# Mixture-of-experts FFN: stationary weights in the first two expert layers, feature-major activations, tiles of 256 slots

**Profiler page.** How to read it: one execution, slowest core, us unless ns; L and a number is a source line. 1 busy time by engine, 2 the same in 40 slices (tenths; PEclk the granted TensorE clock), 3 DMA queues, 4 the chain that set the end, 5 groups by cost and what they waited for, 6 DMA issues and landing times.

```text
span 612.0 us, 15052 instructions
## 1 busy us (share of the span) xinstructions
PE 532.8 (87%) x3171; PEld 449.3 (73%) x3172; DVE 359.9 (59%) x591; ACT 200.2 (33%) x416; POOL 291.7 (48%) x384
## 2 busy tenths in 40 slices
PE   7945779999999999999999999999999999943072
PEld 5415658888888888888888888888888888832051
DVE  4789936555555554555555455555545554559984
ACT  6705314323312342342224222331432121264072
POOL 2154736645643465465336633663564333325900
PEclk9976879999999999999999999999999999996568
DMA  8920056312311132132113311111111267139026
GB/s 268 429 87 0 1 201 211 106 43 87 118 53 43 61 110 77 57 117 83 43 34 103 111 43 34 41 36 43 34 43 34 87 208 237 42 105 336 0 72 203
DMA packets 36400, 61.84 MB, mean 101 GB/s; under 512 B 4288, under 2 KB 25152, under 8 KB 35744
## 3 DMA queue, kind: packets, MB, share of 16 engines
q1 hardware_dynamic: 28864, 37.79, 19.3%
q0 software_dynamic: 6672, 18.23, 9.3%
q10 hardware_dynamic: 848, 5.64, 2.3%
HBM read 48.53 MB, written 13.11 MB: 101 GB/s over the span
## 4 chain that ended last, share of the span: by engine, by line
PE 76%; DVE 13%; issue 3%; POOL 3%; DMA 3%; POOLq 1%; ACT 1%; DVEq 0%; SPq 0%; ACTq 0%
PE bank L1090 20%; PE bank L1092 20%; PE bank L1091 20%; PE bank L1097 12%; DVE slot L943 4%; PE bank L1010 2%; DVE amax L948 2%; PE bank L1028 1%; DMA out<-stage 1%; DVE slot L818 1%; POOL slot L459 1%; DVE stage L978 1%; DMA slot<-in_x 1%; DVE slot L828 1%; POOL ring L449 1%
## 5 line engine op out<-in xcount | busy, mean ns | idle before, releaser
L500 POOL DMA_INDIRECT pair_rows<-y,put_now x68 | 68.5, 1007 | 126.5 <-DVE y L925 101.7
L1090 PE MATMUL bank<-ring,h1T_rest 128*128 x272 | 112.6, 414 | 0.4 <-issue 0.4
L1092 PE MATMUL bank<-ring,h1T_rounded 128*128 x272 | 107.6, 396 | 0.0
L1091 PE MATMUL bank<-ring,h1T_rounded 128*128 x272 | 107.4, 395 | 0.0
L915 DVE TENSOR_TENSOR h<-bank,b_b 128x512 f32<-128x512 f32 x68 | 47.0, 692 | 93.6 <-PE bank L1092 93.6
L449 POOL TENSOR_TENSOR ring<-stage,ring (+1 forms) x64 | 80.8, 1283 | 41.3 <-ACT ring L565 25.6
L488 POOL DMA_INDIRECT rows<-in_x,take_now x71 | 70.9, 999 | 61.8 <-POOL take_now L485 58.2
L619 ACT ACTIVATE h1T_rounded<-bank 128x512 fp32r<-128x512 f32 x68 | 40.9, 601 | 168.0 <-PE bank L1097 168.0
L902 DVE TENSOR_TENSOR h<-bank,b_b 128x512 f32<-128x512 f32 x68 | 47.1, 692 | 65.4 <-PE bank L1092 63.4
L1090 PE MATMUL bank<-ring,h2T_rest 128*128 x272 | 82.2, 302 | 1.6 <-DVE h2T_rest L890 1.6
L1097 PE MATMUL bank<-ident,h 128*128 128x128 f32 x544 | 81.9, 273 | 0.5 <-DVE h L902 0.5
(11 more groups left out here) (185 smaller groups left out, 844.8 us busy)
## 6 DMA issues: line engine op xcount, KB each, us to landing
stage<-in_w SPq DMA_DIRECT2D x48, 256.0 KB, 2.8
slot<-pair_rows SPq DMA_DIRECT2D x8, 1024.0 KB, 5.8
slot<-in_x SPq DMA_DIRECT2D x8, 512.0 KB, 6.5
stage<-in_w SPq DMA_DIRECT2D x2, 2048.0 KB, 10.2
b_b<-in_b ACTq DMA_DIRECT2D x2, 2048.0 KB, 12.6
slot<-in_x SPq DMA_DIRECT2D x4, 1024.0 KB, 11.2
out<-stage SPq DMA_DIRECT2D x8, 512.0 KB, 3.1
rows<-in_x,take_now POOLq DMA_INDIRECT x71
```

Of the source, the lines that this page charges most:

```text
L500: nc.gpsimd.indirect_dma_start(pair_rows, bass.IndirectOffsetOnAxis(ap=put_now[b][:, 0:1].bitcast(U32), axis=0), y[b][:, :], None).then_in ...
L1090: PE.matmul(psum[:, 0:width], part[1], rounded, start=(k == 0), stop=False)
L1091: PE.matmul(psum[:, 0:width], part[0], rest, start=False, stop=False)
L1092: last = PE.matmul(psum[:, 0:width], part[0], rounded, start=False, stop=(k == chunks - 1))
```

**Starting point.**

| | before |
|---|---|
| Time, median of 3 (us) | 614.11 |
| Profiled execution: span (us) | 612.0 |
| TensorE busy, share of the span | 532.8 us, 87% |
| TensorE weight loads | 449.3 us, 73% |
| VectorE / ScalarE / GpSimd busy | 359.9 / 200.2 / 291.7 us |
| Tiles (bias adds of the first layer) | 68 |
| Chain that ended last | PE 76%, DVE 13%, issue 3%, POOL 3%, DMA 3% |

**Task.**

```
xn = rms_w * x * rsqrt(mean(x*x) + 1e-6)
gate = xn @ wg_W + wg_b + (cond @ gg_W + gg_b)
topk_w, topk_i = top_k(softmax(gate), 2)
h1 = relu(x @ W1[e] + b1[e])            # 256 -> 512
h2 = relu(h1 @ W2[e] + b2[e])           # 512 -> 512
out_e = h2 @ W3[e] + b3[e]              # 512 -> 256
y = sum over the two experts of topk_w * out_e
out = x + (clip(round(y / i_scale)) @ sign_quantized(weight).T) * w_scale * i_scale + bias
```

**Modification.** The first two layers take a 128x128 block of weights as the stationary operand and stream the activations, which are kept with features on the partitions, 256 slots at a time. The products so come out feature-major: the transposes of h1 and h2 go, and the bias becomes a column that ScalarE adds with the relu, in place in PSUM, before it rounds. VectorE forms the rests. The third layer still streams its weights, once for each half of the tile. A tile is 256 slots, and every expert has at least two. The ring of three experts becomes two fixed sides, chosen by the parity of the tile, and each expert's weights are written into both; the rounding stays on ScalarE and the rest of the weights moves from GpSimd to VectorE. At most eight chunks are prepared in a turn, for the next tile's side. TensorE's turn is layer 1 of a tile, the transposes of the next tile's rows, layer 3 of the tile before, and layer 2 of the tile.

```diff
-    NT = (2 * T + E * (P - 1)) // P
-    NT += NT % 2
-    FULL = 2 * T // P // 2
+    TW = 2 * P
+    FULL = 2 * T // TW
+    NT = FULL + 2 * (E - 2)
+    NU = 2 * NT
...
-        RING = 3
         SLOT = 2 * WE
+        FILL = 2 * EC
         ring_at = (nc.sbuf_base + 31) // 32 * 32
-        ring = sb("ring", [P, RING * SLOT], F32R)
+        ring = sb("ring", [P, 2 * SLOT], F32R)
+        room = [sb(f"room{n}", [P, SLOT]) for n in range(2)]
         stage = sb("stage", [P, 2 * WE])
         slots = [nc.alloc_sbuf_tensor_at(f"slot{n}", [P, SLOT], F32, offset=ring_at + n * SLOT * 4)
-                 for n in range(RING)]
+                 for n in range(2)] + room
...
-        xt = [sb(f"xt_{n}", [P, H], F32R) for n in ("rounded", "rest")]
-        h1 = sb("h1", [P, M])
-        h2 = sb("h2", [P, M])
-        h1T = [[sb(f"h1T{b}_{n}", [P, M], F32R) for n in ("rounded", "rest")] for b in range(2)]
-        h2T = [[sb(f"h2T{b}_{n}", [P, M], F32R) for n in ("rounded", "rest")] for b in range(2)]
+        xt = [sb(f"xt_{n}", [P, HK * TW], F32R) for n in ("rounded", "rest")]
+        h1T = [sb(f"h1T_{n}", [P, MK * TW], F32R) for n in ("rounded", "rest")]
+        h2T = [sb(f"h2T_{n}", [P, MK * TW], F32R) for n in ("rounded", "rest")]
...
-        p_l1, p_l2, p_l3, p_t0, p_t1, p_t2 = bank[:6]
+        p_l1, p_l2, p_l3, p_t0 = bank[0:2], bank[2:4], bank[4], bank[5]
...
+        def raw_chunk(piece):
+            at = piece % (2 * FILL) // FILL * WE + piece % EC * CH
+            return stage[:, bass.ds(at, CH)]
...
+            with sp.Fori(1, E // 2) as turn:
+                for slot in range(2):
+                    sp.wait_ge(chunks_done, turn * 2 * FILL + (slot - 1) * FILL)
+                    load_expert(2 * turn + slot, slot)
+                    sp.wait_ge(expert_in[slot], 16 * turn + 16)
+                    sp.sem_inc(raw_ready, FILL)
...
+            def hidden(tile, n, e, psum, bias, done, biased, dst, ready):
+                i = tile + n
+                for b in range(2):
+                    act.wait_ge(done, 2 * i + b + 1)
+                    for m in range(2):
+                        part = psum[b][:, m * TW:(m + 1) * TW]
+                        last = nc.scalar.activation(part, part, ACT.Relu, bias=bias[:, bass.ds(e * MK + (2 * b + m), 1)])
+                    last.then_inc(biased, 1)
+                    act.wait_ge(biased, 2 * i + b + 1)
+                    nc.scalar.activation(dst[:, b * 2 * TW:(b + 1) * 2 * TW], psum[b][:, :], ACT.Copy).then_inc(ready, 1)
+            def fill_some(tile, n):
+                i = tile + n
+                done = act.value_load(pace_i[0:1, bass.ds(i, 1)], min_val=EC, max_val=FILL * E)
+                goal = act.value_load(pace_i[0:1, bass.ds(i + 1, 1)], min_val=EC, max_val=FILL * E)
+                with act.If(done < goal):
+                    if later(tile, n, 1):
+                        act.wait_ge(l3_done, i)
+                    with act.Fori(done, goal) as piece:
+                        act.wait_ge(raw_ready, piece + 1)
+                        round_chunk(piece, 1 - n % 2)
+            def turn(tile, n, last=False):
+                if not last:
+                    e = expert(tile, n)
+                    hidden(tile, n, e, p_l1, b1_col, l1_done, h1_biased, h1T[0], h1T_rounded)
+                    fill_some(tile, n)
+                    e = expert(tile, n)
+                    hidden(tile, n, e, p_l2, b2_col, l2_done, h2_biased, h2T[0], h2T_rounded)
...
-            step(V.tensor_scalar(n_tiles[:, :], n_tiles[:, :], 1.0, None, ALU.max))
+            step(V.tensor_scalar(n_tiles[:, :], n_tiles[:, :], 2.0, None, ALU.max))
...
+            step(V.tensor_scalar(pace[:, :], pace[:, :], 1.0, 2.0, ALU.add, ALU.min))
+            step(V.tensor_scalar(pace[:, :], pace[:, :], float(EC), None, ALU.mult))
+            V.memset(pace_i[:, NT:NT + 1], FILL * E)
+            step(V.scalar_tensor_tensor(pace_i[:, 0:NT], tile_x[:, :], float(FILL), pace[:, :], ALU.mult, ALU.add))
...
+            def rest_of_hidden(tile, n, psum, rounded, dst, ready):
+                i = tile + n
+                for b in range(2):
+                    col = slice(b * 2 * TW, (b + 1) * 2 * TW)
+                    dve.wait_ge(rounded, 2 * i + b + 1)
+                    V.tensor_tensor(dst[1][:, col], psum[b][:, :], dst[0][:, col].bitcast(F32),
+                                    ALU.subtract).then_inc(ready, 1)
+            def split(piece, side):
+                at = side * SLOT + piece % EC * (2 * CH)
+                V.tensor_tensor(ring[:, bass.ds(at + CH, CH)], raw_chunk(piece), ring[:, bass.ds(at, CH)].bitcast(F32),
+                                ALU.subtract).then_inc(chunks_done, 1)
+            def split_some(tile, n):
+                i = tile + n
+                done = dve.value_load(pace_i[0:1, bass.ds(i, 1)], min_val=EC, max_val=FILL * E)
+                goal = dve.value_load(pace_i[0:1, bass.ds(i + 1, 1)], min_val=EC, max_val=FILL * E)
+                with dve.If(done < goal):
+                    with dve.Fori(done, goal) as piece:
+                        dve.wait_ge(chunks_rounded, piece + 1)
+                        split(piece, 1 - n % 2)
+            def features(tile, n):
+                dve.wait_ge(t0_done, tile + n + 1)
+                V.tensor_copy(xt[0][:, :], p_t0[:, :]).then_inc(xt_rounded, 1)
+                dve.wait_ge(xt_rounded, tile + n + 1)
+                V.tensor_tensor(xt[1][:, :], p_t0[:, :], xt[0][:, :].bitcast(F32), ALU.subtract).then_inc(xt_ready, 1)
+            def results(tile, n):
+                i = tile + n
+                e = dve.value_load(tile_e[0:1, bass.ds(i, 1)], min_val=0, max_val=E - 1)
+                dve.wait_ge(l3_done, i + 1)
+                if later(tile, n, 1):
+                    for h in range(2):
+                        dve.wait_ge(scattered[h], 16 * i)
+                V.tensor_tensor(y_both[:, :].rearrange("p (h o) -> p h o", h=2),
+                                p_l3[:, :].rearrange("p (h o) -> p h o", h=2),
+                                b3_b[:, bass.ds(e * H, H)].unsqueeze(1).to_broadcast([P, 2, H]),
+                                ALU.add).then_inc(y_ready, 1)
+            def turn(tile, n, last=False):
+                if not last:
+                    rest_of_hidden(tile, n, p_l1, h1T_rounded, h1T, h1T_ready)
+                    features(tile, n + 1)
+                if later(tile, n, 1):
+                    results(tile, n - 1)
+                if not last:
+                    split_some(tile, n)
+                    rest_of_hidden(tile, n, p_l2, h2T_rounded, h2T, h2T_ready)
+                if isinstance(tile, int):
+                    weights_of_pairs(2 * n)
+                    weights_of_pairs(2 * n + 1)
...
-            def product(psum, lhs, chunks, width, e, first, done):
-                slot_at = e % RING * SLOT
-                for k in range(chunks):
-                    at = 2 * CH * (first + k * width // CH) + k * width % CH
-                    rounded = ring[:, bass.ds(slot_at + at, width)]
-                    rest = ring[:, bass.ds(slot_at + (at + CH), width)]
-                    part = [t[:, k * P:(k + 1) * P] for t in lhs]
-                    PE.matmul(psum[:, 0:width], part[1], rounded, start=(k == 0), stop=False)
-                    PE.matmul(psum[:, 0:width], part[0], rest, start=False, stop=False)
-                    last = PE.matmul(psum[:, 0:width], part[0], rounded, start=False, stop=(k == chunks - 1))
-                last.then_inc(done, 1)
-            def transposes(psum, src, chunks, done):
-                for k in range(chunks):
-                    last = PE.transpose(psum[:, k * P:(k + 1) * P], src[:, k * P:(k + 1) * P], ident[:, :])
-                last.then_inc(done, 1)
...
+            def weights(side, first, k, width, col, cols):
+                at = side * SLOT + (2 * CH * (first + k * width // CH) + k * width % CH + col)
+                return ring[:, bass.ds(at, cols)], ring[:, bass.ds(at + CH, cols)]
+            def layer(psum, side, first, chunks, src, done):
+                for m in range(MK):
+                    dst = psum[m // 2][:, m % 2 * TW:(m % 2 + 1) * TW]
+                    for k in range(chunks):
+                        part = src[0][:, k * TW:(k + 1) * TW]
+                        rounded, rest = weights(side, first, k, M, m * P, P)
+                        PE.matmul(dst, rounded, part, start=(k == 0), stop=False)
+                        PE.matmul(dst, rest, part, start=False, stop=False)
+                    for k in range(chunks):
+                        rounded, _ = weights(side, first, k, M, m * P, P)
+                        last = PE.matmul(dst, rounded, src[1][:, k * TW:(k + 1) * TW], start=False, stop=(k == chunks - 1))
+                    if m % 2:
+                        last.then_inc(done, 1)
+            def transpose_rows(tile, n):
+                for h in range(2):
```

(220 more changed lines are left out.)

168 lines of the change are left out of this document (31 added, 137 removed).

**Predicted.** It took TensorE, never idle and at full clock, to set the expert stage's pace. 614 - 28 (tiles) + 20 (fill stalls) + 3 (tables, last tile) = 609, less a little for overlapping fills: 606 us, between 586 and 626.

**Outcome.** Slower: a run takes 11.3% more time than it did.

| | before | after |
|---|---|---|
| Time, median of 4 (us) | 614.50 | 684.49 (682.40 to 685.18) |
| Ratio of the times, 95% interval | | 1.1133 (1.1105 to 1.1162) |
| Span of the profiled execution (us) | 612.0 | 680.7 |
| First layer-1 matmul to end of the last layer 3 (us) | 81.25 to 544.8: 463.6 | 84.45 to 613.7: 529.2 |
| From there to the end (us) | 67.2 | 67.0 |

The kernel became 11% slower. The prologue is 3.2 us longer, the end is the same, and 66 us of the 69 us by which the profiled executions differ lie in the expert stage. The tiles are counted from the bias-relu passes of ScalarE, 280 at eight a tile.

A forecast was written before the change was run, and what follows sets the result against it.

The forecast's parts named there:

- The sum for TensorE's own work: Expert stage: 100 matmul steps x 0.119 = 11.9 us per 256-slot tile against 13.4 us for two old tiles.
- 36 tiles: Expert stage: likeliest count of 256-slot tiles, between 34 and 38, giving 428 us, 28 us less.
- layer 3 and the transposes barely cover the bias, relu and rounding of layer 1: Each turn: 3.3 us of TensorE work covers ScalarE's about 3 us for both halves and VectorE's 0.69 us more, barely.
- The step that failed: About 15 filling turns: ScalarE rounds eight chunks from 6.2 us, VectorE follows; stall about 1.3 us each, 20 us in all.
- The small term: Wider routing tables and a longer last tile: some 3 us more.
- The slower path that the prediction named: ScalarE's chain misses cover by 0.5 us every turn, fills by 2 us: 18 us more, near 622; slower overall 0.27.

**Why the prediction was wrong.**

It forecast 606 us, faster; the kernel took 684.49 us against 614.50 us, ratio 1.1133 (1.1105 to 1.1162).

The main cause: in the 15 turns that write an expert's weights into a side, TensorE waited 69.7 us in all for VectorE, which formed the rests of the weights in a loop over a register, behind two register loads. With those eight subtractions written out and the loads moved to the start of the turn, and nothing else touched, the kernel took 604.34 us, and TensorE's wait was 17.8 us.

The sum for TensorE's own work was right. The prediction put a tile of 256 slots at 11.9 us, against 13.4 us for two old tiles; a turn that neither fills a side nor follows one that does took 11.85 us. It counted on 36 tiles, and there were 35, which is 12 us in its favour, by luck. It also said that layer 3 and the transposes barely cover the bias, relu and rounding of layer 1; in turns without a fill they did.

The step that failed is "VectorE follows, and the next layer 1 starts near 13.2 us, a stall of about 1.3 us, 20 us in all". In one such turn, read from the trace, the next layer 1 started 17.2 us after the one before, with a stall of 5.25 us. The prediction named no price for a subtraction; with the rounding begun 6.2 us into the turn and 0.60 us for the first chunk, its 13.2 us leave VectorE 6.4 us for eight, 0.80 us each. The 4.0 us that were missing have three parts, all on VectorE:

- It was not free. It ended its bias of the results 8.2 us into the turn, 1.4 us after the 6.8 us at which the prediction would have it start.
- Nothing was allowed for the start of the loop: 1.60 us passed between that bias and the first subtraction, with two register loads of 0.30 us in it.
- In the loop a subtraction came every 0.95 us, 7.35 us for eight, 1.0 us more than the prediction left for them; written out, eight took 4.90 us. Writing them out, with fixed addresses in place of addresses in registers, by itself brought 684.49 us down to 621.82 us (one run); which of the two weighs more was not tried. Moving the loads to the turn's start as well took off another 17.5 us.

ScalarE was late too, but hid behind VectorE: it began to round 6.9 us into the turn and took 5.5 us for eight chunks, where the prediction had 6.2 and 4.8 us.

The prediction also had no price for the clock, which it took as full throughout. After the stall of 5.3 us the granted clock was 0.50, the 1.2 GHz level, for the first 3.2 us of layer 1, and a matmul came every 0.21 us instead of every 0.119 us; after the next stall, of 4.5 us, it was 0.50 for over 5 us, and that turn, with no fill of its own, took 14.43 us. With TensorE kept busy on stand-in matmuls during the stall the clock stayed at 1.00 and the time fell by 22.4 us to 662.06 us, though layer 1 still had to wait for VectorE. Behind the stalls of 1.3 us that the two edits on VectorE left, the clock stayed at 1.00. The Trainium skill, "TensorE: Matmul & The Clock Gate", Part 1, tells of the same two levels and says that the slow one is the default, which activity releases; the trace agrees, with 0.50 behind the stall and 1.00 behind the stand-ins.

On control flow, the Trainium skill, "Advanced Engine Details and Errata", section "Control Flow Timing", gives about 108 ns for a compare-and-branch. Here VectorE's 120 in the loop of the subtractions have a median of 56 ns, so the measurement decides; the branch is the smaller part, beside three address computations of 99 ns (median) for each subtraction.

So the loss can be added up from the turns, as an estimate. 35 turns of 11.85 us are 41 us less than the 456 us of before, and the stalls are 70 us more. The 14 turns behind a stall of 4.5 us or more ran another 1.6 to 2.8 us longer each, 31 us in all, which is put down to the lower clock behind the stalls; the run with stand-in matmuls gave back 22.4 us. The longer prologue, the first turn and the last tile make some 8 us. That is 68 us, beside the 69 us by which the profiled executions differ.

The small term, 3 us for wider routing tables and a longer last tile, was too small by about that much again: the prologue grew by 3.2 us, and the first turn and the last tile cost some 5 us more beyond the steady turns than they did before.

The slower path that the prediction named, ScalarE missing its cover in every turn, did not come about: turns without a fill kept 11.85 us unless they followed a stall. Its price does not add up either: 0.5 us in each of 36 turns is 18 us before any fill, and 606 us with 18 us more is 624 us, not 622.

With the eight subtractions written out and the loads moved, a filling turn took 13.4 us with a stall of 1.3 us, close to the prediction's 13.2 and 1.3 us, but by another way: VectorE started later than it allowed and subtracted faster. That this kernel's 604.34 us lie so near the forecast 606 us also owes 12 us to the one tile fewer. With VectorE's subtractions left out altogether the kernel took 605.39 us (one run), so forming the rests that way costs no more than leaving them out. It was the loop, the loads ahead of it and the clock behind the stalls that turned a gain of 1.4% (604.34 us against 613.34 us of the kernel before in the same series) into a loss of 11%.

**What to carry to other kernels.**

When work moves to another engine into a loop over a register, price the step from start to start with its address arithmetic and branch, not by the duration of the operation, and price the register loads ahead of it; if the trip count is fixed, write the loop out. A resource that becomes free only late in a turn (here one of two sides) makes all that refills it serial, so add up that chain in order, engine by engine. Price a stall of TensorE of several microseconds at more than its length, by what the lower clock behind it costs: here 1.6 to 2.8 us a turn, behind stalls of 4.5 to 5.3 us.

**What the runs showed of the hardware that was not expected.**

- The profile's named releaser can be wrong when an engine's own register loads stand ahead of the instruction: a gap of 1.60 us was put down to ScalarE, whose chunk had been ready for over 2 us, and what was left of it with the subtractions written out, 1.16 us, vanished when VectorE's loads were moved.
- Looped subtractions of 0.69 us came 0.95 us apart, written out 0.61 us: without the loop one overlaps the end of the other.
- TensorE's clock stayed at 1.00 behind stalls of 1.3 us and was 0.50 behind stalls of 4.5 and 5.3 us; in the second case it was at 0.50 for over 5 us, with matmuls running all the while.
- ScalarE's loop of the same form cost it much less, eight roundings of 0.63 us in 5.52 us, 0.69 us each.
